# Four graph layers on eight cores: u and v as one wide product, a bias product over 128 rows, and new order lists

## The diff under test

For groups 0 to 2, u and v become one product of 512 columns into the group's two banks, one graph per bank, behind z; group 3 keeps them apart. The GCN bias product takes 128 rows, of which 126 are zero, in place of 2. W a now follows the last PT and px:3, and the wait for its copy moves from Dn_cols:3 to h:3. VectorE adds the epsilon of each norm, which GpSimd did. All four lists have a new order.

```diff
 PE_ORDER
-    warm:0 warm:1 warm:2 warm:3 Dn_cols:0 warm:4 S_product:0 D_rows:0 S_product:1 Dn_cols:1 warm:5 px:0 D_rows:1
-    Dn_cols:2 S_product:2 px:1 h_first D_rows:2 wa_product Dn_cols:3 px:2 D_rows:3 W2_sums h:1 qk_product h:2
-    S_product:3 y:0 ss:0 px:3 y:1 ss:1 py:0 h:3 d_rows:0 py:1 y:2 x1T:0 ss:2 d_rows:1 wh:0 x1T:1 wh1_rows:0 d_rows:2
...
-    nx:1 hp:3 agg:1 nx:2 x3T:0 agg:2 u:0 nx:3 z:0 agg:3 x3T:1 wrow:0 z:1 x3T:2 z:2 u:1 pcols:0 v:0 wrow:1 u:2 x3T:3 v:1
-    pcols:1 z:3 u:3 wrow:2 v:2 wrow:3 pcols:2 v:3 pcols:3
+    warm:0 warm:1 warm:2 warm:3 warm:4 warm:5 Dn_cols:0 S_product:0 Dn_cols:1 S_product:1 Dn_cols:2 D_rows:0
+    S_product:2 D_rows:1 px:0 D_rows:2 px:1 Dn_cols:3 px:2 h_first h:1 W2_sums D_rows:3 h:2 qk_product y:0 S_product:3
+    ss:0 y:1 px:3 ss:1 wa_product py:0 d_rows:0 h:3 py:1 y:2 ss:2 x1T:0 d_rows:1 wh:0 py:2 wh1_rows:0 x1T:1 y:3 ss:3
...
+    hp:3 agg:1 nx:2 z:0 x3T:0 agg:2 uv:0 nx:3 x3T:1 z:1 wrow:0 agg:3 pcols:0 x3T:2 z:2 uv:1 uv:2 wrow:1 x3T:3 z:3
+    pcols:1 wrow:2 u_last v_last wrow:3 pcols:2 pcols:3
 DVE_ORDER
-    const loops HT_of:0 HT_of:1 D_inv:0 HT_of:2 PT_of:0 mask_of:0 D_inv:1 PT_of:1 D_inv:2 mask_of:1 HT_of:3 px_low:1
-    W1_low W2_sum PT_of:2 wa_cols D_inv:3 r_low_front:0 W2_center px_low:2 r_low_front:1 PT_of:3 h_var:0 px_low:3
+    const HT_of:0 HT_of:1 HT_of:2 loops D_inv:0 D_inv:1 mask_of:0 PT_of:0 D_inv:2 PT_of:1 mask_of:1 PT_of:2 HT_of:3
+    px_low:1 px_low:2 W1_low W2_sum D_inv:3 r_low_front:0 W2_center r_low_front:1 h_var:0 PT_of:3 r_low_front:2 y_of:0
...
 ACT_ORDER
-    S_of:0 x2_of:0 S_of:1 px_copy W1_high S_of:2 x2_of:1 px_high:1 gamma_W2 beta_W2 r_of:0 r_high:0 px_high:2 r_sq:0
-    x2_of:2 x2_of:3 W2_high r_of:1 adjTm_of:0 r_high:1 adjTm_of:1 uv_raw r_sq:1 S_of:3 r_of:2 r_sq:2 r_high:2 h_mean2:0
+    S_of:0 S_of:1 S_of:2 px_copy px_high:1 W1_high px_high:2 beta_W2 gamma_W2 r_of:0 r_high:0 x2_of:0 r_sq:0 W2_high
+    x2_of:1 r_of:1 uv_raw r_high:1 r_of:2 r_sq:1 x2_of:2 S_of:3 r_sq:2 h_mean2:0 adjTm_of:0 r_high:2 px_high:3
...
 POOL_ORDER
-    identity HTB_of:0 HTB_of:1 deg_rsqrt:0 deg_rsqrt:1 HTB_of:2 AT_of:0 AT_of:1 HTB_of:3 deg_rsqrt:2 beta_sum xb_of:0
-    sq_sum:0 r_low_back:0 W2_low r_low_back:1 xb_of:1 xb_of:2 sq_sum:1 h_rstd:0 xb_of:3 h_rstd:1 r_low_back:2
+    identity HTB_of:0 HTB_of:1 HTB_of:2 AT_of:0 AT_of:1 AT_of:2 deg_rsqrt:0 HTB_of:3 AT_of:3 deg_rsqrt:1 beta_sum
+    xb_of:0 r_low_back:0 W2_low sq_sum:0 r_low_back:1 sq_sum:1 h_rstd:0 r_low_back:2 xb_of:1 h_rstd:1 deg_rsqrt:2
...
+        def u_of(g, q):
+            return rows_of(g, 1)[:, q, :] if g == NG - 1 else ps[:, 2 * g + q, 0:D]
+        def v_of(g, q):
+            return rows_of(g, 0)[:, q, :] if g == NG - 1 else ps[:, 2 * g + q, D:2 * D]
...
             def wa_product():
                 pe.wait_ge(l_gat, 16 * 3)
+                pe.wait_ge(s_PT, done(NG - 1))
...
             def Dn_cols(g):
-                if g == NG - 1:
-                    pe.wait_ge(s_wa, 1)
...
             def h(g):
+                if g == NG - 1:
+                    pe.wait_ge(s_wa, 1)
...
             def agg(g):
-                mm(rows_of(g, 0), neg_ones[:], neg_bias[:].unsqueeze(1).to_broadcast([2, G, D]), start=True, stop=False)
+                mm(rows_of(g, 0), bias_lhs[:], bias_rhs[:].unsqueeze(1).to_broadcast([N, G, D]), start=True, stop=False)
...
+            def uv(g):
+                pe.wait_ge(s_ftlo[3], done(g))
+                pe.wait_ge(s_uvlo, 1)
+                pe.wait_ge(s_z, done(g))
+                for q in range(G):
+                    last = split_product(ps[:, 2 * g + q, :], lambda s, k: FT[s][:, g, k, q, :], lambda w, k: WUV[w][:, k, :])
+                last.then_inc(s_u, 1)
...
             def bias_rows():
-                T.tensor_scalar(neg_ones[:], ones[0:2, 0:N], -1.0, None, ALU.mult)
+                T.tensor_scalar(bias_lhs[:], mean_row[:], -float(DH), None, ALU.mult)
+                T.tensor_scalar(bias_rhs[:], ones[:], 0.0, None, ALU.mult)
...
             def norm_statistics(layer, g):
                 last.then_inc(s_stat[layer], 1)
+                dve.drain()
+                T.tensor_scalar(vare[:, layer, g, :], mv[:, layer, g, :, 1], EPS, None, ALU.add).then_inc(s_vare[layer], 1)
...
             def norm_scale(layer, g):
-                pool.wait_ge(s_stat[layer], done(g))
-                P.tensor_tensor(vare[:, layer, g, :], mv[:, layer, g, :, 1], eps[:], ALU.add)
-                pool.drain()
+                pool.wait_ge(s_vare[layer], done(g))
                 P.tensor_tensor(rstd[:, layer, g, :], vare[:, layer, g, :], neg_half[:], ALU.pow).then_inc(s_rstd[layer], 1)
```

More of the change, by code:

```diff
@@ L7 @@
 PE_ORDER = """
-    warm:0 warm:1 warm:2 warm:3 Dn_cols:0 warm:4 S_product:0 D_rows:0 S_product:1 Dn_cols:1 warm:5 px:0 D_rows:1
-    Dn_cols:2 S_product:2 px:1 h_first D_rows:2 wa_product Dn_cols:3 px:2 D_rows:3 W2_sums h:1 qk_product h:2
-    S_product:3 y:0 ss:0 px:3 y:1 ss:1 py:0 h:3 d_rows:0 py:1 y:2 x1T:0 ss:2 d_rows:1 wh:0 x1T:1 wh1_rows:0 d_rows:2
-    py:2 y:3 ss:3 wh:1 hp:0 wh1_rows:1 x1T:2 py:3 d_rows:3 wh:2 wh1_rows:2 hp:1 x1T:3 wh:3 nx:0 wh1_rows:3 hp:2 agg:0
-    nx:1 hp:3 agg:1 nx:2 x3T:0 agg:2 u:0 nx:3 z:0 agg:3 x3T:1 wrow:0 z:1 x3T:2 z:2 u:1 pcols:0 v:0 wrow:1 u:2 x3T:3 v:1
@@ L13 @@
-    pcols:1 z:3 u:3 wrow:2 v:2 wrow:3 pcols:2 v:3 pcols:3
+    warm:0 warm:1 warm:2 warm:3 warm:4 warm:5 Dn_cols:0 S_product:0 Dn_cols:1 S_product:1 Dn_cols:2 D_rows:0
+    S_product:2 D_rows:1 px:0 D_rows:2 px:1 Dn_cols:3 px:2 h_first h:1 W2_sums D_rows:3 h:2 qk_product y:0 S_product:3
+    ss:0 y:1 px:3 ss:1 wa_product py:0 d_rows:0 h:3 py:1 y:2 ss:2 x1T:0 d_rows:1 wh:0 py:2 wh1_rows:0 x1T:1 y:3 ss:3
+    wh:1 hp:0 d_rows:2 wh1_rows:1 py:3 x1T:2 wh:2 d_rows:3 wh1_rows:2 hp:1 x1T:3 wh:3 nx:0 wh1_rows:3 hp:2 agg:0 nx:1
@@ L14 @@
+    hp:3 agg:1 nx:2 z:0 x3T:0 agg:2 uv:0 nx:3 x3T:1 z:1 wrow:0 agg:3 pcols:0 x3T:2 z:2 uv:1 uv:2 wrow:1 x3T:3 z:3
+    pcols:1 wrow:2 u_last v_last wrow:3 pcols:2 pcols:3
 """
 DVE_ORDER = """
-    const loops HT_of:0 HT_of:1 D_inv:0 HT_of:2 PT_of:0 mask_of:0 D_inv:1 PT_of:1 D_inv:2 mask_of:1 HT_of:3 px_low:1
-    W1_low W2_sum PT_of:2 wa_cols D_inv:3 r_low_front:0 W2_center px_low:2 r_low_front:1 PT_of:3 h_var:0 px_low:3
-    y_of:0 r_low_front:2 h_var:1 v0:0 y_of:1 ATd_of:0 mask_of:2 v0:1 norm0:0 norm0:1 r_low_front:3 h_var:2 smask_cols
@@ new lines @@
+    px_low:1 px_low:2 W1_low W2_sum D_inv:3 r_low_front:0 W2_center r_low_front:1 h_var:0 PT_of:3 r_low_front:2 y_of:0
+    px_low:3 h_var:1 wa_cols ATd_of:0 y_of:1 v0:0 v0:1 norm0:0 h_var:2 mask_of:2 norm0:1 ATd_of:1 y_of:2 r_low_front:3
+    v0:2 leaky:0 mask_of:3 h_var:3 smask_cols e_rec:0 norm0:2 y_of:3 ATd_of:2 v1:0 leaky:1 v0:3 e_rec:1 v1_stat:0
+    norm0:3 ATd_of:3 bias_rows norm1:0 leaky:2 v1:1 e_rec:2 v1_stat:1 leaky:3 v1:2 norm1:1 e_rec:3 v1_stat:2 v2_stat:0
+    v1:3 norm1:2 norm2:0 v1_stat:3 x3_low:0 v2_stat:1 norm1:3 norm2:1 uz:0 v2_stat:2 w_max:0 norm2:2 p_row:0 x3_low:1
@@ L24 @@
+    x3_low:2 v2_stat:3 v3:0 norm2:3 uz:1 w_max:1 uz:2 p_row:1 x3_low:3 w_max:2 v3:1 uz:3 p_row:2 w_max:3 norm3:0
+    p_row:3 v3:2 v3:3 norm3:1 norm3:2 norm3:3
 """
 ACT_ORDER = """
-    S_of:0 x2_of:0 S_of:1 px_copy W1_high S_of:2 x2_of:1 px_high:1 gamma_W2 beta_W2 r_of:0 r_high:0 px_high:2 r_sq:0
-    x2_of:2 x2_of:3 W2_high r_of:1 adjTm_of:0 r_high:1 adjTm_of:1 uv_raw r_sq:1 S_of:3 r_of:2 r_sq:2 r_high:2 h_mean2:0
-    px_high:3 UV_high h_mean2:1 r_of:3 mean0:0 r_sq:3 r_high:3 norm0:0 x1_copy:0 h_mean2:2 mean0:1 norm0:1 wh_cols:0
@@ L29 @@
[L29 to L33, removed]
@@ L34 @@
-    norm2:3 p_cols:0 p_exp:1 x3_high:3 p_cols:1 z_of:3 mean3:0 p_exp:2 mean3:1 norm3:0 p_exp:3 p_cols:2 p_cols:3
-    norm3:1 mean3:2 mean3:3 norm3:2 norm3:3
+    S_of:0 S_of:1 S_of:2 px_copy px_high:1 W1_high px_high:2 beta_W2 gamma_W2 r_of:0 r_high:0 x2_of:0 r_sq:0 W2_high
+    x2_of:1 r_of:1 uv_raw r_high:1 r_of:2 r_sq:1 x2_of:2 S_of:3 r_sq:2 h_mean2:0 adjTm_of:0 r_high:2 px_high:3
+    adjTm_of:1 h_mean2:1 r_of:3 UV_high mean0:0 r_sq:3 norm0:0 x2_of:3 h_mean2:2 mean0:1 x1_copy:0 norm0:1 r_high:3
@@ new lines @@
+    wh_cols:0 x1_copy:1 score_of:0 e_exp:0 mean0:2 h_mean2:3 wh_scaled:0 wh_cols:1 norm0:2 h_neg:0 score_of:1 h_exp:0
+    x1_copy:2 e_exp:1 mean0:3 wh_scaled:1 wh_cols:2 norm0:3 score_of:2 h_neg:1 x1_copy:3 h_exp:1 mean1:0 e_exp:2
+    norm1:0 wh_scaled:2 wh_cols:3 nx_copy:0 score_of:3 h_neg:2 mean1:1 h_exp:2 norm1:1 e_exp:3 tanh:0 wh_scaled:3
+    nx_copy:1 mean1:2 h_neg:3 h_exp:3 mean2:0 norm1:2 norm2:0 tanh:1 nx_copy:2 x3_high:0 z_of:0 mean1:3 mean2:1
+    adjTm_of:2 tanh:2 norm1:3 norm2:1 nx_copy:3 x3_high:1 p_exp:0 mean2:2 z_of:1 norm2:2 tanh:3 p_cols:0 x3_high:2
@@ L36 @@
+    adjTm_of:3 z_of:2 mean2:3 norm2:3 p_exp:1 x3_high:3 p_cols:1 z_of:3 mean3:0 p_exp:2 mean3:1 p_exp:3 p_cols:2
+    norm3:0 p_cols:3 norm3:1 mean3:2 norm3:2 mean3:3 norm3:3
 """
 POOL_ORDER = """
-    identity HTB_of:0 HTB_of:1 deg_rsqrt:0 deg_rsqrt:1 HTB_of:2 AT_of:0 AT_of:1 HTB_of:3 deg_rsqrt:2 beta_sum xb_of:0
```

(48 more changed lines are left out.)

## What the kernel has to compute

```
def _layernorm(x, eps=1e-05): return (x - mean(x)) / sqrt(var(x) + eps)

# layer 0, hypergraph convolution, twice: out = D^-1 H B^-1 H^T (x W^T) + b
h = layer_norm(relu(hypergraph_conv(x, adj, W1, b1)), gamma, beta)      # 512 features
x = _layernorm(x + (hypergraph_conv(h, adj, W2, b2) + x))
# layer 1, attention
Wh = x @ W; e = leaky_relu(Wh @ a[:256] + (Wh @ a[256:]).T)
x = _layernorm(x + elu(softmax(where(adj > 0.5, e, NEG_INF), axis=1) @ Wh))
# layer 2
x = _layernorm(x + tanh(gcn_norm(adj) @ (x @ W) + b))
# layer 3
q, k = split(x @ Wqk); v = x @ Wv
w = (1 / sqrt(256)) * mask * sum(q * (adj @ (k * mask)), axis=-1)
x = _layernorm(x + softmax(w)[:, None] * v)
```

## Where the time went without the edit

| what | value |
|---|---|
| median of 3 runs | 114.32 us |
| profiled execution, its own time | 114.37 us |
| span of its slowest core (core 2) | 112.5 us |
| spans of the 8 cores | 107.8 to 112.5 us |
| TensorE busy | 97.4 us (87%) |
| VectorE / ScalarE / GpSimd busy | 58% / 60% / 57% |
| mean granted TensorE clock of core 2 | 0.957 |

### One profiled run, no edit

One profiled execution on the slowest core, in us unless ns is written; L12 is line 12 of the kernel. 1 busy time (PEld: TensorE's weight loads), 2 busy tenths in 40 slices (PEclk: granted clock), 3 DMA queues, 4 the chain that ended last, 5 costly groups with the idle time before them and its releaser, 6 DMA issues.

```text
span 112.5 us, 1996 instructions; the slowest of 8 cores (107.8 to 112.5 us)
## 1 busy us (share of the span) xinstructions
PE 97.4 (87%) x608; PEld 86.4 (77%) x608; DVE 65.3 (58%) x244; ACT 67.7 (60%) x173; POOL 64.1 (57%) x102
## 2 busy tenths in 40 slices
PE   5799994899999999999999779779999999998000
PEld 4499983899999999988988457568797899997000
DVE  1274575436220667754847973674837587988920
ACT  0404679677999606942469798979449692252330
POOL 2061542919999859759886734888866430340430
PEclk9999999769999999999999999999999999999855
DMA  3979983100000000000000000000000000002065
GB/s 95 285 182 282 268 252 138 47 6 0 0 0 3 6 0 0 0 3 6 0 0 0 0 0 0 3 0 0 6 0 0 0 3 0 0 6 93 3 186 94
DMA packets 4303, 5.52 MB, mean 49 GB/s; under 512 B 1090, under 2 KB 3268, under 8 KB 4164
## 3 DMA queue, kind: packets, MB, share of 16 engines
q1 hardware_dynamic: 3428, 5.38, 16.9%
q10 hardware_dynamic: 864, 0.02, 0.4%
HBM read 4.34 MB, written 1.05 MB: 48 GB/s over the span
## 4 chain that ended last, share of the span: by engine, by line
PE 63%; DMA 14%; issue 7%; ACT 4%; POOLq 2%; SPq 2%; DVE 2%; POOL 1%; DVEq 0%
PE ps L290 14%; DMA raw_gat<-in_gat_w 14%; PE ps L297 12%; PE ps L410 10%; PE ps L483 4%; PE ps L473 3%; PE ps L503 3%; PE ps L372 3%; PE ps L441 2%; PE ps L424 2%; PE ps L330 2%; PE ps L490 2%; POOLq L1067 1%; ACT VY L919 1%; ACT r L827 1%
## 5 line engine op out<-in xcount | busy, mean ns | idle before, releaser
L663 DVE BATCH_NORM_STATS2 bn<-VY 128x6 f32<-128x256 f32 x32 | 12.1, 418 | 6.1 <-POOL VY L1034 3.4
L1065 POOL TENSOR_TENSOR rstd<-vare,neg_half 128x2 f32<-128x2 f32 x16 | 11.3, 704 | 2.6 <-issue 0.5
L962 ACT ACTIVATE X<-VY,nmr,rstd 128x256 f32<-128x256 f32 x16 | 9.4, 594 | 1.7 <-POOL nmr L1068 1.5
L290 PE MATMUL ps<-wuv_hi,FT_hi 128*128 128x256 f32 x32 | 10.0, 313 | 0.0
L1063 POOL TENSOR_TENSOR vare<-mv,eps 128x2 f32<-128x2 f32 x16 | 3.3, 208 | 11.6 <-DVE mv L666 11.3
L410 PE MATMUL ps<-w_hi,r_hi 128*128 128x258 f32 x32 | 9.6, 299 | 0.0
L410 PE MATMUL ps<-w_lo,r_hi 128*128 128x258 f32 x32 | 9.0, 282 | 0.0
L410 PE MATMUL ps<-w_hi,r_lo 128*128 128x258 f32 x32 | 9.0, 281 | 0.0
L290 PE MATMUL ps<-wuv_hi,FT_lo 128*128 128x256 f32 x32 | 9.0, 281 | 0.0
L290 PE MATMUL ps<-wuv_lo,FT_hi 128*128 128x256 f32 x32 | 9.0, 281 | 0.0
L297 PE MATMUL ps<-raw_gat,r 128*128 128x258 f32 x32 | 8.0, 393 | 0.8 <-ACT r L827 0.7
(11 more groups left out here) (146 smaller groups left out, 305.3 us busy)
## 6 DMA issues: line engine op xcount, KB each, us to landing
X<-in_x SPq DMA_DIRECT2D x1, 1024.0 KB, 8.9
raw_w<-in_w_t SPq DMA_DIRECT2D x2, 512.0 KB, 9.7
out_x<-X SPq DMA_DIRECT2D x4, 256.0 KB, 2.9
adj_one<-in_adj_t SPq DMA_DIRECT2D x1, 512.0 KB, 3.9
raw_qk_t<-in_wqk_t SPq DMA_DIRECT2D x1, 512.0 KB, 9.0
raw_gat_t<-in_gat_w_t SPq DMA_DIRECT2D x1, 256.0 KB, 10.0
raw_gat<-in_gat_w SPq DMA_DIRECT2D x1, 256.0 KB, 15.6
raw_gcn<-in_gcn_w SPq DMA_DIRECT2D x1, 256.0 KB
```

Of the source, the lines that this page charges most:

```text
L290: last = mm(dst, left(s, k), right(w, k), start=k == 0 and n == 0, stop=k == KD - 1 and n == len(PARTS) - 1)
L663: T.bn_stats(bn6[:, layer, g, q, :], V[:, g, q, :])
L962: A(X[:, g, G - 1, :], V[:, g, G - 1, :], ACT.Identity, scale=rstd[:, layer, g, G - 1:G], bias=nmr[:, layer, g, G - 1:G]).then_inc(s_xna[l ...
L1065: P.tensor_tensor(rstd[:, layer, g, :], vare[:, layer, g, :], neg_half[:], ALU.pow).then_inc(s_rstd[layer], 1)
```

## On the chip

Run time went up by 0.94%.

The changed kernel takes 114.78 us (median of 20 runs, 114.14 to 115.65), the kernel before 114.05 us beside it. The ratio is 1.0094 (95% interval 1.0063 to 1.0126). The prediction was 110.5 us.

A forecast was written before the change was run, and what follows sets the result against it. TensorE was taken as the bound, busy for 87% of the span. Terms 3.2 + 0.45 + 0.7 = 4.3 us, kept as 3.8 because engine handovers return some, gave 110.5 us, range 108.2 to 112.8.

The forecast's parts named there:

- The wide product: Products of u and v: half as many matmuls of double width save 0.15 us per group, 0.45 us in all.
- the end counted as zero: Kernel end: v:2 ahead of the last u (+1.44 us), last pcols no longer behind v:2 and v:3; counted as zero.
- W a's wait: Early on TensorE: moving W a removes 1.41 us idle before it and 0.35 us before the next product.
- The front: Early TensorE work around W a: waits, slow px and low clock removed, about 3.2 us gained.
- the half-clock time behind W a: px matmuls after W a's stall: about 1.0 us of slow px saved, perhaps 0.5 us more at the low clock.
- W2's preparation would cap the front: Before y:0: W2_low ends near 28 us and y:0 starts there, capping the gain near 4 us.
- The case against a gain: W2 chain holds y:0 to about 32 us, TensorE's clock falls again: 114.8 us; within 1% 0.08, slower 0.04.
- The bias product over 128 rows: GCN bias product, 0.42 us each: at the pace of the u columns, four give back 0.7 us.
- The epsilon: Epsilon of the norms: moves between engines at nearly equal latency.

## Afterwards

### Why the prediction was wrong

**The main cause.** Layers 0 to 2 became faster, and layer 3 gave back more than that. With the new lists through layer 2 alone the kernel took 112.57 us, a ratio of 0.990; with the whole change the ratio is 1.009. With u and v apart and the four list ends of layer 3 as before, but everything else changed, it was 0.995 (0.993 to 0.997). With u and v apart and the new list ends it was 1.011 (1.004 to 1.018). These last two kernels differ in the list ends of layer 3 alone, so the new list ends cost about 1.6%. The wide product in these ends, which is the change itself, makes no clear difference (1.009); in the former list ends it was worse, 1.034.

How the list ends cost that is read from the traces. w_max:1, VectorE's maximum for the softmax of group 1, starts 25.9 us behind layer 2's first GCN product in place of 23.1 on the fastest cores. Behind it VectorE works with few gaps to its last norm (idle 1.7 of 13.3 us, before 1.9 of 14.6). As v3:0, the result of group 0, is done by then, 1.3 us less are left there; of the 2.8 us 1.5 us remain, and the rest of the span grows from 41.3 to 42.8 us. w_max:1 needs wrow:1, TensorE's step that turns the sums of uz:1 into a row, and two lists hold it back for nearly as long. TensorE's list has uv:1 and uv:2 ahead of it, 5.61 us without a break on the slowest core, where before u:1, pcols:0 and v:0 took 3.35 us, and reaches it at 95.23 us. VectorE's list has v3:0 and norm2:3 ahead of uz:1, whose sums are done at 94.95 us. Which of the four list ends does most of it was not run by itself and stays open.

**The failing step: the end counted as zero.** I argued the end of the kernel, from group 1's softmax on, from TensorE's products alone, with v:2 ahead of the last u and the last pcols freed from v:2 and v:3, and put it at nothing. TensorE's last product, v:3, did end earlier, at 96.7 us in place of 99.5 on the fastest cores, but the span became 0.5 us longer, and what lies behind the first GCN product 1.5 us longer. The sum lacked when the softmax of group 1 can start. From there VectorE's queue (for each group uz, w_max, p_row for the row of softmax values, v3 and its statistics) sets the end, and TensorE waits for it, 0.60 us for the sums of uz:3 and 0.86 us for a softmax row on the fastest core.

**W a's wait was one core's wait.** I took 1.41 us of waiting and about 1 us of slow px from the slowest core. This term was mis-sized. The timelines of TensorE before on cores 6, 0 and 1 show that the wait was not common (L319 is W a):

```profile
16.82 0.95 PE L319 MATMUL ps<-a_sb,raw_gat_t 128*128 128x2 f32 x8
...
17.47 1.05 PE L319 MATMUL ps<-a_sb,raw_gat_t 128*128 128x2 f32 x8 [0.28 <-DMA raw_gat<-in_gat_w]
...
19.71 0.95 PE L319 MATMUL ps<-a_sb,raw_gat_t 128*128 128x2 f32 x8
```

On six of the eight cores no idle time was put down to the weights; only the 0.35 us behind VectorE's copy was common. The front was worth 1.1 us by the runs, where I summed 3.2: with the new lists through layer 2 alone the ratio was 0.990. Part of the early lead was moved work: y:0 came 2.6 us sooner on the fastest core (28.5 to 25.9), but at the end of h:3, with W a and S_product:3 caught up, the lead was 1.0 us.

**The clock did not stop falling.** I booked the half-clock time behind W a as saved. It moved: in the profiled runs before, cores 0 and 2 had such a spell around 20 to 24 us and core 4 around 8 to 12; with the change, cores 0, 5 and 7 have one between 7 and 15 us, and core 5 is the slowest. With two more warm products seven cores kept the clock through the first 20 us, but the late eighth did not, and the kernel took 116.01 us.

**What held.** That W2's preparation would cap the front held: on the slowest core y:0 waits its last 0.39 us for the low part of W2. The case against a gain, in which TensorE's clock falls again, was right that it would fall, but it did not fall through W2, and the front was a gain all the same. The bias product over 128 rows in place of 2 fell in the chain of waits from 0.43 to 0.23 us in three groups (the first group's does not lie on it), 0.6 us for an expected 0.7. The Trainium skill ("TensorE: Matmul & The Clock Gate", section "Wait — 56ns, not 53.3ns?") gives 215.7 ns from start to start for 512 columns at full clock; the 0.23 us of the 128-row product in the chain is near it. The wide product takes 2.81 us for twelve matmuls against twice 1.43, a gain of 0.05 us per group where I took 0.15. Neither shows in the time: with bias product and epsilon changed, but layer 3 as before, the kernel took 113.25 us (ratio 0.995) against 112.57 us (0.990) without them, and the wide product makes no clear difference in the new list ends. The epsilon, added on VectorE in place of GpSimd, is nearly equal in latency (1.16 us from the last statistics to the last norm, 1.21 before). It does load VectorE (from the start of v3:2 to that of v3:3 takes 2.21 us there in place of 1.92), yet back on GpSimd the kernel took 115.29 us, so it is not the loss.

### What to carry to other kernels

Before a step is booked as gained, look at it on all cores: the profiled slowest core shows the waits of a bad run, and some of them are nobody else's. When a product is made wider, ask who reads its first half: it saved 0.05 us per group on TensorE, and the list ends laid out for it cost about 1.6% of the time. And in a tail, add up the in-order list of the engine that ends last, not of the one that is busiest on average, and follow what its first steps wait for into the other lists.

### What the runs showed of the hardware

A core's clock can fall after sparse work, but idle time alone does not decide it. Here is the busy time of TensorE on core 5 of the changed kernel (window in us, length, busy us and instructions, granted clock, DMA share, GB/s):

```profile
5.00:6.00 1.00, 0.61 (x3) 1.00 0.99 259
6.00:7.00 1.00, 0.35 (x3) 1.00 0.96 287
7.00:8.00 1.00, 0.30 (x4) 0.91 0.86 283
8.00:14.00 6.00, 6.00 (x29) 0.50 0.89 259
```

and on core 3 of the kernel before, which did nothing for two microseconds and kept 2.4 GHz:

```profile
5.00:6.00 1.00, 0.00 (x0) 1.00 1.17 304
6.00:7.00 1.00, 0.00 (x0) 1.00 0.98 295
7.00:8.00 1.00, 0.61 (x3) 1.00 0.84 263
8.00:14.00 6.00, 6.00 (x30) 1.00 1.04 300
```

For that, core 5 ran most of its S products and part of its first px at 1.2 GHz. What tells the two apart was not settled.

In its queue, a product over 2 rows cost more than one over 128. In the chain of waits the bias product took 0.42 to 0.43 us in every group before, over 2 rows, and 0.23 us in the three groups after that lie on it, over 128 rows. By itself it did not become shorter: its rows in the timeline take 0.49 to 0.50 us before and 0.47 to 0.59 us after. The Trainium skill ("TensorE: Matmul & The Clock Gate", section "Why this matters for your kernels") says that a single matmul over 32 rows takes the same time as one over 128; the rows agree with that for 2 rows and float32r operands. What changed is the overlap: over 128 rows it starts 0.24 to 0.35 us before the end of the row ahead of it on core 2, over 2 rows 0.07 us. The profile models these ends, and why the overlap differs was not settled.
